# Filling products of TensorE split into steps that follow x tile 0, which is loaded and measured in two column halves

### What does this kernel compute?

```python
x = x + attention(layernorm(x), Wq, bq, Wk, bk, Wv, bv, Wo, bo)   # causal
x = x + ffn(layernorm(x), w_gate, w_up, w_down)

def _bitlinear(x, w):
    scale = jnp.mean(jnp.abs(w))
    q = jnp.round(jnp.clip(w / (scale + EPS), -1.0, 1.0))
    return x @ (q * scale).T
# ffn: _bitlinear(_bitlinear(h, w_gate) * _bitlinear(h, w_up), w_down), inner width 1376
```

### What was edited?

The load of x tile 0 becomes two transfers, columns 0 to 255 first, then columns 256 to 511 with the constants; every later load is issued behind one transfer more. The statistics of tile 0 are taken over each half as it arrives, and one aggregation joins them. The filling products become 8 of 128 columns, then 5 of 64 columns once both halves are measured, one of 64 columns once the power is taken, and two of 64 columns behind the last transpose of x tile 0.

```diff
-FIRST_FILL = 11
+FIRST_FILL = 8
+STATS_FILL = 5
@@ load_x
                 if tt == 0:
-                    sp.dma_start(xa[:, (NT - 1) * D:], x0c).then_inc(x_loaded[0], 16)
+                    sp.dma_start(x_tile(0, 0, D // 2), x0c[:, 0:D // 2]).then_inc(x_half_loaded, 16)
+                    sp.dma_start(xa[:, NT * D - D // 2:], x0c[:, D // 2:]).then_inc(x_loaded[0], 16)
@@ moments
-                v.wait_ge(counted, n + 1)
-                dve.bn_aggr(mv[:, tt, :], stats[:, tt, :]).then_inc(done, 1)
+                v.wait_ge(counted, n + (2 if counted is stats_ready else 1))
+                dve.bn_aggr(mv[:, tt, :], stats_halves[:] if tt == 0 else stats[:, tt, :]).then_inc(done, 1)
@@ statistics
+                if tt == 0:
+                    v.wait_ge(x_half_loaded, 16)
+                    dve.bn_stats(stats_halves[:, 0:6], x_tile(0, 0, D // 2)).then_inc(stats_ready, 1)
+                    v.wait_ge(x_loaded[0], 16)
+                    dve.bn_stats(stats_halves[:, 6:12], x_tile(0, D // 2, D)).then_inc(stats_ready, 1)
+                    return
@@ tensor
+            def fill(n, cols):
+                for _ in range(n):
+                    mm(ps[:, FILL_BANK, 0:cols], ones[:], ones[:, 0:cols], start=True, stop=True)
+
             def keep_busy():
-                for _ in range(FIRST_FILL):
-                    mm(ps[:, FILL_BANK, 0:P], ones[:], ones[:], start=True, stop=True)
+                fill(FIRST_FILL, P)
+                pe.wait_ge(stats_ready, 2)
+                fill(STATS_FILL, P // 2)
+                pe.wait_ge(rstd_ready, 1)
+                fill(1, P // 2)
@@ x_transposed, at its end
+                if (n, part) == (0, XPARTS[0] - 1):
+                    assert FILL_BANK not in BANKS[("x", 0)]
+                    fill(2, P // 2)
```

More of the change, by code:

```diff
@@ L224, in preln_block @@
         fscale = sb("fscale", [P, 2], F32)
+        stats_halves = sb("stats_halves", [P, 12], F32)
         stats = sb("stats", [P, NT + QT, 6], F32)
@@ L262, in preln_block @@
         x_loaded = [sem(f"x_loaded{t}") for t in range(NT)]
+        x_half_loaded = sem("x_half_loaded")
         xr_loaded = sem("xr_loaded")
```

### What did one profiled run look like?

The page is one execution under the profiler, slowest core; times in us unless marked ns, Lnnn a source line. Parts: engine busy times, 40 slices in busy tenths (PEclk is TensorE's granted clock), DMA queues, the critical chain, the costliest instruction groups (busy, mean ns, idle before and its releaser), DMA issues.

```text
span 127.6 us, 3932 instructions; the slowest of 8 cores (125.2 to 127.6 us)
## 1 busy us (share of the span) xinstructions
PE 121.5 (95%) x1590; PEld 96.8 (76%) x1590; DVE 75.4 (59%) x253; ACT 74.7 (59%) x116; POOL 55.5 (44%) x106
## 2 busy tenths in 40 slices
PE   6879999999999999999999999999999999999991
PEld 6759878975798858588785765867987667799980
DVE  0450097738898489897595966599930544221241
ACT  4031304249998996999858697581669437144500
POOL 7320031008000199962996656950139578030530
PEclk9986999999999999999999999999999999999999
DMA  4699999999999999200000000000000000000022
GB/s 89 189 293 292 345 303 314 311 324 321 328 291 278 209 336 360 69 5 0 0 5 0 8 0 5 0 5 5 0 5 0 0 5 0 0 5 0 0 83 87
DMA packets 6321, 15.53 MB, mean 122 GB/s; under 512 B 576, under 2 KB 832, under 8 KB 6304
## 3 DMA queue, kind: packets, MB, share of 16 engines
q1 hardware_dynamic: 6304, 15.29, 38.9%
HBM read 14.76 MB, written 0.52 MB: 120 GB/s over the span
## 4 chain that ended last, share of the span: by engine, by line
PE 91%; DMA 3%; DVE 2%; issue 1%; ACT 1%; POOL 0%
PE ps L943 16%; PE ps L840 13%; PE ps L853 11%; PE ps L886 10%; PE ps L868 10%; PE ps L957 8%; PE ps L905 7%; PE ps L824 6%; PE ps L922 6%; DMA xa<-in_x0c 3%; PE ps L810 2%; PE ps L875 1%; PE ps L930 1%; ACT probs L550 1%; DVE xa L621 1%
## 5 line engine op out<-in xcount | busy, mean ns | idle before, releaser
L644 DVE CUSTOM_DVE_ANT_0 ps<-ps,future 128x256 f32<-128x256 f32 (+1 forms) x64 | 33.4, 593 | 6.4 <-PE ps L868 6.4
L550 ACT ACTIVATE probs<-ps 128x896 f32<-128x896 f32 (+1 forms) x24 | 19.9, 879 | 8.8 <-PE ps L886 8.7
L840 PE MATMUL ps<-xT,wk_sb 128*128 128x256 f32 (+1 forms) x72 | 19.2, 381 | 0.0
L853 PE MATMUL ps<-wv_sb,xT 128*128 128x256 f32 x64 | 16.7, 386 | 0.0
L840 PEld LDWEIGHTS ps<-xT,wk_sb 128*128 128x128 f32 x72 | 12.6, 207 | 4.1 <-issue 3.3
L511 POOL TENSOR_TENSOR il<-inter,ih 128x256 f16<-128x256 f32 (+1 forms) x12 | 7.6, 630 | 18.0 <-ACT ih L590 17.7
L886 PEld LDWEIGHTS ps<-q_sb,k_sb 32*128 32x128 f32 x384 | 11.9, 186 | 3.0 <-ACT probs L550 1.7
L868 PE MATMUL ps<-k_sb,q_sb 32*128 32x256 f32 (+1 forms) x128 | 13.6, 516 | 0.3 <-issue 0.2
L886 PE MATMUL ps<-q_sb,k_sb 32*128 32x128 f32 (+1 forms) x384 | 13.4, 276 | 0.3
L853 PEld LDWEIGHTS ps<-wv_sb,xT 128*128 128x128 f32 x64 | 11.6, 190 | 2.4 <-ACT probs L550 0.4
L943 PE MATMUL ps<-x2h,tg 128*128 128x128 f16 (+1 forms) x88 | 12.2, 219 | 0.0
(11 more groups left out here) (82 smaller groups left out, 234.3 us busy)
## 6 DMA issues: line engine op xcount, KB each, us to landing
wg_sb<-in_wg SPq DMA_DIRECT2D x4, 688.0 KB, 14.2
wu_sb<-in_wu SPq DMA_DIRECT2D x4, 688.0 KB, 21.2
wd_sb<-in_wd SPq DMA_DIRECT2D x5, 512.0 KB, 16.1
wk_sb<-in_wk SPq DMA_DIRECT2D x4, 256.0 KB, 8.5
wq_sb<-in_wq SPq DMA_DIRECT2D x4, 256.0 KB, 9.2
wo_sb<-in_wo SPq DMA_DIRECT2D x1, 1024.0 KB, 20.6
xa<-in_xk SPq DMA_DIRECT2D x3, 256.0 KB, 8.2
wv_sb<-in_wv SPq DMA_DIRECT2D x2, 256.0 KB, 7.2
```

What stands on the lines that cost most here:

```text
L550: act.activation(probs[qt][t % PROBS[qt]][:, 2 * n:2 * n + 2, 0:cols], pair, ACT.Exp, scale=HD ** -0.5).then_inc(exp_done[qt], 1)
L644: dve.tensor_tensor_reduce(out=part, in0=part, in1=future[:, lo:L], scale=1.0, scalar=NEG, op0=ALU.add, op1=ALU.max, accum_out=mx[blk % 2] ...
L840: i = mm(place(("k", half, n), 0, LQ)[:, lo:hi], wk_sb[:, n, P * c:P * c + P], xT[:, c, LQ * half + lo:LQ * half + hi], start=(c == 0), st ...
L853: i = mm(place(("v", late, n), 0, HF), xT[:, c, P * at:P * at + P], wv_sb[:, half, c, :], start=(c == 0), stop=(c == NC - 1))
```

### How fast was the old version?

| | |
|---|---|
| time, median of 3 runs (lowest to highest) | 129.17 us (129.12 to 129.51) |
| profiled execution: its own time, its span | 129.41 us, 127.6 us |
| busy share of the span: PE, DVE, ACT, POOL | 95%, 59%, 59%, 44% |
| span of cores 0 to 7, us | 127.6, 125.2, 127.0, 125.5, 125.8, 126.1, 127.5, 125.4 |
| mean granted TensorE clock of cores 0 to 7 | 0.987, 1.000, 1.000, 1.000, 1.000, 0.998, 0.986, 1.000 |

### What was predicted before the run?

TensorE's start on the key products and its clock bound the kernel. Minus 1.5 us for the clock, plus up to 0.2 us for later loads, with core 2's 127.0 us as second limit: minus 1.1 us, 128.1 us, range 127.2 to 129.6.

### What happened to the run time?

New time over old: 1.020, so slower.

| | before | after |
|---|---|---|
| time, median (lowest to highest) | 129.14 us (129.12 to 129.51) | 131.2 us (130.91 to 132.94) |
| ratio to before, 95% interval | | 1.020 (1.0125 to 1.0277) |
| profiled execution: time, span | 129.41 us, 127.6 us | 131.44 us, 129.7 us |

The account below looks back on a forecast made before the run.

Parts of the forecast that it names:

- filling products between the waits: TensorE before the first key products: one 1.40 us idle stretch becomes several under 0.8 us, clock holds, minus 1.5 us.
- the late cores: Cores 0 and 6, whose TensorE clock fell to 0.50; on core 0 for at least 3 us, 1.5 us of work lost.
- The later issue of every load behind x tile 0: Load queue: each load issued 0.43 us later; core 2's wait for wk grows by nothing if byte-limited, 0.2 us if issue-limited.
- The half statistics: Measuring x tile 0 by halves shortens its chain before the key products by up to 0.3 us, mostly ending waiting for wk.
- The last step of the sum: Whole kernel: slowest span goes from 127.6 to some 126.5 us, minus 1.1 us, giving 128.1 us.
- a second limit: Core 2, at full clock, ends at 127.0 us and also bounds the slowest span.
- the fall of the clock on two cores: TensorE on cores 0 and 6: clock at 0.50, on core 0 after the idle stretch, 1.5 us of work lost there.

Follow-up runs that it names:

- the first four experiments: Against the kernel before, on one chip: stepped 64-column filling alone 1.008; split load alone 1.016; split load with stepped 128-column filling 1.009, also with x tile 0 normalised earlier 1.011.

### Why was the prediction wrong?

The forecast was 128.1 us, faster by 1.1 us; measured were 131.2 us, slower by 2.1 us and outside the range.

**The main cause.** Two parts of the change cost time, and the slowest core pays both. (Every ratio here is to the kernel before on the same chip.) First, splitting the load of x tile 0 brought x tile 1 later and costs every core 0.7 to 1.0 us: with the same 128-column filling products, the median core took 126.8 us with the split load and 126.1 us with one transfer, and the kernel 1.009 and 0.9995 of the time before. Second, filling products of 64 columns leave TensorE at its lower clock for longer: with one transfer, products of 64 columns gave 1.008 and products of 128 columns 0.9995. In the changed kernel five cores reached full clock only at 10.1 to 13.5 us, where before all had it by 6.2 us. Over all profiled executions with stepped filling, full clock came later than 10 us on 8 of 24 cores with 64-column products and on none of 24 with 128-column products, none of which was later than 7.3 us. The slowest core lost 1.44 us up to the first products of queries and keys (18.73 against 17.29 us in the chains of waits) and 0.5 us in a new wait at 70 us, of 2.1 us in all. On that chip the slowest core before had lost clock too, at least 3 us at half speed, so that the late rise partly took the place of an old loss.

**The step that failed: filling products between the waits were to hold the clock on the late cores, minus 1.5 us.** The pause was indeed filled: where TensorE idled 1.40 us on the slowest core before, cores 1, 2 and 5 now had no pause, cores 3 and 4 had 0.3 and 0.4 us, and the longest was 0.8 us on core 0. But I counted only idle time and took every filling product to be as good as another. A row of the kernel before was there to warn of it: 22 matmul instructions of the filling took 4.68 us, 213 ns each, twice what the same shape takes at full clock, so the engine was not yet at full clock in the stretch whose filling was cut. What was at stake was first the rise and only then the fall. In the profiled execution the fall to half clock for about 3 us was still there on one core (mean clock 0.987), and the late rise had come on five.

The idea itself held at another width. With the split load and the old filling ahead of all waits, a core fell to half clock in 4 of 4 executions (12 of 32 cores); with the split load and the same steps in 128-column products in none of 13. With the 64-column products of the change it was 5 of 7.

**The later issue of every load behind x tile 0, priced at 0.2 us in the wait for the first block of wk.** Right in kind, wrong in place and size. The transfer that mattered was x tile 1, because VectorE takes its statistics before it normalises x tile 0. It landed near 6.1 us on the median core, where its statistics had begun at about 5.1 us before; on one core whose chain shows it both times it went from 5.15 to 6.15 us, a full microsecond for one issue of 0.46 us. Normalising of x tile 0 began 0.9 us later.

**The half statistics, to shorten the x chain by up to 0.3 us that mostly ends in a wait.** This held, but the wait was another one. The second half landed about when the whole tile had (4.1 us in the median both times), a half takes 0.43 us and the whole 0.69 us, and the 0.26 us ended in the wait for x tile 1 and not in that for wk. The Trainium skill, page "DMA: Bandwidth & Descriptors", section "Rules for kernel authors", advises against cutting one transfer into two by partitions, since both halves share the same engines; here the cut was by columns, and the second half wasn't early either.

**What the sum left out.** The filling products stand on TensorE's own path. At the lower clock the twelve instructions between the waits took 2.82 us and ended at 7.81 us, though the first part was normalised at 7.26 us. The two products behind the transposes took 0.75 us more at the lower clock and 0.4 us at full clock. With one transfer and 128 columns, where every core had its clock early, the stepped filling made the median core 0.5 us longer (126.1 against 125.6 us) and spared the slowest core its fall (none of 7 executions against 4 of 9); the two cancel in the ratio of 0.9995.

**The last step of the sum doesn't follow.** It took the 127.0 us of core 2, which held full clock, as a second limit, and still came out at 126.5 us for the slowest core, though nothing in it made core 2 shorter. With that limit at most 0.6 us of the 127.6 us could go, which makes 128.6 us and not 128.1 us.

**The baseline.** I priced the fall of the clock on two cores as a loss that every execution has. On the chip of the result that fits the narrow 129.12 to 129.51 us. On the chip of the first four experiments the same kernel took 127.87 us, with a core fallen to a mean clock of 0.987 in 1 of 18 executions. There, next to nothing was to be gained.

**What stays open.** Why narrow products delay the rise is not shown, only that they do. No two kernels that differ in the width alone ran on the same chip, so the price of the width in microseconds is less sure than the clock behind it. Where the 0.5 us at 70 us comes from is open too: in the two chains of waits followed there (the changed kernel, and the split load alone) VectorE is 0.45 us late into a maximum, with "issue" as the reason. Nor was it tried why x tile 1 slips by more than one issue. And whether load and narrow products together cost more than their sum can't be told from 1.015 (1.004 to 1.026), measured for the whole change on a second chip.

### What carries over to other kernels?

A filling product should be as wide as its weight load is long; here a narrower one held TensorE nearly as long (418 against 431 ns at the lower clock) and left it at its lower clock. Wide ones, spread over the waits, did keep the clock here, at a price of 0.5 us for every core: that pays only where falls are common. Before splitting a transfer to get its first half sooner, look at what is issued behind it and who on the same engine stands ahead of the work that is to gain: in order, the next tile's lateness is this tile's lateness. And read the clock at the start of a span from the length of one kind of matmul, not from the clock column.

### What did the runs show of the hardware?

- The granted clock reads 1.00 up to a core's first clock record, even at the lower level: 6 matmuls in a microsecond at "1.00" on one core, 10 on another in the same execution, and mean clocks of 0.999 and 1.000 on the two slowest cores. The Trainium skill, page "TensorE: Matmul & The Clock Gate", section "Seeing it yourself", warns not to trust single clock events; here the events that there are fit the instruction lengths (on the slowest core four matmul instructions of the keys take 0.85 us up to 13.36 us and 0.44 us behind it, with the event at 13.47 us), while on five profiled cores of the experiments no event stands at all.
- The matmul instructions of float32 products against a fresh 128x128 weight load last nearly the same at 64 and at 128 columns at the lower level (418 and 431 ns), and the weight loads 218 to 219 ns both times.
- Full clock can come late though TensorE is busy: the slowest core of the changed kernel, with 64-column filling products, was busy all but 0.4 us from 1.11 us on and had no full clock before 13.4 us.
- One transfer of 272 KB cut into two column halves was complete no sooner (4.1 us in the median both times), and the 256 KB behind it came about 1.0 us later.
- One kernel in three sets of runs: 129.14, 127.87 and 129.13 us in the median. In the second set one execution in 18 had a core fallen to a mean clock of 0.987, in the third 4 of 9, and in the profiled execution of the first there were two such cores.
